# A graph and MLP kernel: more segment sums in two float32r parts, other waits for the first gathers of the second direction, another spread of sums over the mixer's turns

### What is the reference?

```python
def _typed_pass(feat, W, bias, src_idx, dst_idx, etypes, norm_per_edge, n):
    proj = jnp.einsum('ni,rio->rno', feat, W)
    m = proj[etypes, src_idx] + bias
    m = m * norm_per_edge[:, None]
    return segment_sum(m, dst_idx, num_segments=n)
...
m_forward = _typed_pass(feat, Wf, forward_bias, src, dst, etypes, norm_f, n)
m_backward = _typed_pass(feat, Wb, backward_bias, dst, src, etypes, norm_b, n)
s = feat @ loop_weight
s = s + s + self_bias
return s + m_forward + m_backward
...
x = x + gnn(xn) + mixer(xn)
x = x + ffn(layernorm(x))
```

### What does the change do?

Four things are done. Forward sums from `WIDE` (286) to 399 all go in two parts, the even ones too (57 more). Every odd sum of the second direction from `M4E` up to the last gathered tile goes in two parts (98 more), with four buffers of its own; ScalarE makes the high part three sums ahead among the gelus, VectorE the low part two ahead. Gathers 16 to 31 wait for the gather 16 places back to land and, in the second direction, for the sum that frees the ring buffer, and no longer for a sum of their own direction. The first eight turns of the row stage take eight sums each, and the other 17 the rest (before, all 25 took six on average).

```diff
--- before.py
+++ after.py
@@ -23,6 +23,7 @@
 UNITS = PAIRS + TX - 2 * PAIRS
 EPS = 1e-5
 ARENA, OHS = 34780, 8
+HM, ML = 4, 7312
 HB, XL, XT = 6, 12 * C + 240, 12
 HALF = 1563
 
@@ -140,6 +141,8 @@
             scope.clear()
             nc.all_engine_barrier()
 
+        with nc.sbuf_tensor("arena_lead", [P, ML], f32), nc.sbuf_tensor("halves_mlp", [P, HM * (2 * C + 2)], f32r) as half_m:
+            pass
         arena = sb("arena", ARENA)
         with nc.sbuf_tensor("x_lead", [P, XL], f32), nc.sbuf_tensor("halves", [P, HB * (2 * C + 2)], f32r) as half_t:
             pass
@@ -729,9 +732,21 @@
         msg = [ar(R2 + j * W, W) for j in range(RING)]
         msg_ones = ar(R2, RING * W).rearrange("p (j w) -> p j w", w=W)[:, :, C]
         oh = [onehot[:, j * P:(j + 1) * P] for j in range(OHS)]
-        hi = [half_t[:, j * (C + 2):(j + 1) * (C + 2)] for j in range(HB)]
-        hi_ones = half_t[:, 0:HB * (C + 2)].rearrange("p (j w) -> p j w", w=C + 2)[:, :, C:C + 2]
-        lo = [half_t[:, HB * (C + 2) + j * C:HB * (C + 2) + (j + 1) * C] for j in range(HB)]
+
+        def half_buffers(x, n):
+
+            w = C + 2
+            return ([x[:, j * w:(j + 1) * w] for j in range(n)], [x[:, n * w + j * C:n * w + (j + 1) * C] for j in range(n)],
+                    x[:, 0:n * w].rearrange("p (j w) -> p j w", w=w)[:, :, C:w].bitcast(f32))
+        hi, lo, hi_ones = half_buffers(half_t, HB)
+        hi_m, lo_m, hi_m_ones = half_buffers(half_m, HM)
+        assert IDXF <= ML and ML + HM * (2 * C + 2) <= STG0
+
+        def parts(n):
+
+            i = rank[n]
+            return (hi[i % HB], lo[i % HB]) if n < TE else (hi_m[i % HM], lo_m[i % HM])
+
         msg_all = ar(R2, RING * W)
         acc = [ar(ACCF, NT * W), ar(R1, NT * W)]
         NARROW, SEG = (1, 6, 7), (2, 3, 6, 7)
@@ -749,9 +764,9 @@
 
             d, j = divmod(m, EC)
             if GS <= j < RING:
-                G.wait(s_sm, d * TE + j - GS + 1)
-            elif m >= RING:
-                G.wait(s_sm, last_step(m - RING) + 1)
+                e.wait_ge(s_ga[m % GS], 16 * (m // GS))
+            if m >= RING:
+                e.wait_ge(s_sm, last_step(m - RING) + 1)
             e.indirect_dma_start(msg[m % RING][:, 0:C], None, table[d], bass.IndirectOffsetOnAxis(
                 ap=idx[d][:, j:j + 1], axis=0)).then_inc(s_ga[m % GS], 16)
 
@@ -785,15 +800,15 @@
             if user[n] is not None:
                 e.wait_ge(s_ac, user[n] + 1)
             if n in rank:
-                i = rank[n]
-                e.wait_ge(s_lo, i + 1)
-                pe.matmul(ps[sum_bank(n)][:, 0:C + 2], oh[n % OHS], hi[i % HB], start=True, stop=False)
-                pe.matmul(ps[sum_bank(n)][:, 0:C], oh[n % OHS], lo[i % HB], start=False, stop=True).then_inc(s_sm, 1)
-                place.pop(n)
+                high, low = parts(n)
+                e.wait_ge(s_lo, rank[n] + 1)
+                pe.matmul(ps[sum_bank(n)][:, 0:C + 2], oh[n % OHS], high, start=True, stop=False)
+                pe.matmul(ps[sum_bank(n)][:, 0:C], oh[n % OHS], low, start=False, stop=True).then_inc(s_sm, 1)
+                place.pop(n, None)
             else:
                 pe.matmul(ps[sum_bank(n)][:, 0:W], oh[n % OHS].bitcast(f32), msg_all[:, ds(place.pop(n), W)],
                           start=True, stop=True).then_inc(s_sm, 1)
-            if n % 4 == 1 and n + 3 < 2 * TE:
+            if n % 4 == 1 and n + 3 < 2 * TE and not all(i in rank for i in range(n + 3, n + 7)):
                 load_places(n + 3)
 
         def sums(e, lo, hi):
@@ -814,30 +829,35 @@
 
         def load_halves(eng, at, n):
 
+            t = n % TE
             _, v = nc.values_load_multi_w_load_instructions(
-                placei[0][0:1, n:n + 4], engines=(eng.engine,), min_val=0, max_val=(RING - 1) * W,
+                placei[n // TE][0:1, t:t + 4], engines=(eng.engine,), min_val=0, max_val=(RING - 1) * W,
                 skip_runtime_bounds_check_because="edge_places takes the tile modulo RING before it multiplies by W")
             at.update((n + i, x) for i, x in enumerate(v) if n + i in rank)
 
         def high_half(e, n):
 
-            i = rank[n]
-            if n % 4 == 1:
-                load_halves(act, high_at, n - 1)
-            for m in range(n - 1, n + 1):
+            d, j = divmod(n, TE)
+            if n not in high_at:
+                load_halves(act, high_at, n - n % 4)
+            for m in range(d * EC + j - 1, d * EC + j + 1):
                 e.wait_ge(s_ga[m % GS], 16 * (m // GS + 1))
-            if i >= HB:
-                e.wait_ge(s_sm, split[i - HB] + 1)
-            act.activation(hi[i % HB][:, 0:C], msg_all[:, ds(high_at.pop(n), C)], ACT.Copy).then_inc(s_hi, 1)
+            before = sharing(n)
+            if before is not None:
+                e.wait_ge(s_sm, before + 1)
+            act.activation(parts(n)[0][:, 0:C], msg_all[:, ds(high_at.pop(n), C)], ACT.Copy).then_inc(s_hi, 1)
 
         def low_half(e, n):
 
-            i = rank[n]
-            if n % 4 == 1:
-                load_halves(vec, low_at, n - 1)
-            e.wait_ge(s_hi, i + 1)
-            vec.tensor_tensor(lo[i % HB], msg_all[:, ds(low_at.pop(n), C)], hi[i % HB][:, 0:C],
-                              ALU.subtract).then_inc(s_lo, 1)
+            high, low = parts(n)
+            if n not in low_at:
+                load_halves(vec, low_at, n - n % 4)
+            e.wait_ge(s_hi, rank[n] + 1)
+            vec.tensor_tensor(low, msg_all[:, ds(low_at.pop(n), C)], high[:, 0:C], ALU.subtract).then_inc(s_lo, 1)
+
+        def split_in(lo, hi):
+
+            return [n for n in range(lo, hi) if n in rank]
 
         def load_columns(n):
 
@@ -862,7 +882,7 @@
                 if n % 4 == 3 and n + OHS - 3 < 2 * TE:
                     onehots(n + OHS - 3, sum_bank(n))
 
-        LEFT = 40
+        LEFT, FIRST_TURNS = 40, 8
 
         def work_upto(s):
             return 6 * min(s, SORTED) + 5 * max(0, s - SORTED)
@@ -872,9 +892,6 @@
 
         def halves_upto(s, ahead):
             return min(TE - LEFT, forward_upto(s + 1) + ahead) if s >= 4 else 0
-
-        split = [n for n in range(TE - LEFT) if n % 2 == 1]
-        rank = {n: i for i, n in enumerate(split)}
 
         WIDE = forward_upto(SORTED + 1)
 
@@ -888,8 +905,18 @@
 
         M1E, KME, M2E, MCE, M3E, M4E = (TE + n for n in (111, 123, 162, 169, 215, 220))
 
+        split = [n for n in range(TE - LEFT) if n % 2 == 1 or n >= WIDE]
+        split_m = [n for n in range(M4E, TE + EC) if n % 2 == 1]
+        rank = {n: i for i, n in enumerate(split + split_m)}
+
+        def sharing(n):
+
+            mine, count = (split, HB) if n < TE else (split_m, HM)
+            i = mine.index(n)
+            return mine[i - count] if i >= count else None
+
         def rows_upto(t):
-            return TE - LEFT + (M1E - TE + LEFT) * t // NT
+            return TE - LEFT + FIRST_TURNS * min(t, 8) + (M1E - TE + LEFT - 8 * FIRST_TURNS) * max(0, t - 8) // (NT - 8)
 
         def keys_upto(t):
             return KME + (M2E - KME) * t // NT
@@ -1080,7 +1107,7 @@
                 nc.gpsimd.memset(acc[0], 0.0).then_inc(s_zf, 1)
                 e.wait_ge(s_pj, SLOTS)
                 nc.gpsimd.memset(msg_ones, 1.0).then_inc(s_ones, 1)
-                nc.gpsimd.memset(hi_ones.bitcast(f32), 1.0).then_inc(s_ones, 1)
+                nc.gpsimd.memset(hi_ones, 1.0).then_inc(s_ones, 1)
                 e.wait_ge(s_post, 1)
                 for h in range(4):
                     e.wait_ge(s_td[h], 16 * NT)
@@ -1303,9 +1330,8 @@
                         edge_slots(1)
                         for j in range(3):
                             V.link(vec.memset(zk[j][:, C:W], 1.0))
-                    for n in range(halves_upto(s - 1, 2), halves_upto(s, 2)):
-                        if n in rank:
-                            low_half(e, n)
+                    for n in split_in(halves_upto(s - 1, 2), halves_upto(s, 2)):
+                        low_half(e, n)
                     add_sums(e, forward_upto(s), forward_upto(s + 1))
 
                 def loop_added(t):
@@ -1392,6 +1418,7 @@
                     if t >= EARLY:
                         add_sums(e, attn_upto(t), attn_upto(t + 1))
                 late_rest(EARLY, NT, 4)
+                vec.memset(hi_m_ones, 1.0)
                 add_sums(e, M3E, M4E)
 
                 def degrees(d):
@@ -1414,15 +1441,24 @@
                         V.mark(vec.scalar_tensor_tensor(xt, rb[d], whas[:, ds(t, 1)], xt, ALU.mult, ALU.add))
                     V.join()
 
+                def add_with_halves(lo, hi):
+
+                    for n in range(lo, hi):
+                        for m in split_in(n + 2, n + 3):
+                            low_half(e, m)
+                        add_sums(e, n, n + 1)
+
+                for n in split_in(M4E, M4E + 2):
+                    low_half(e, n)
                 e.wait_ge(s_bi, 32)
                 e.wait_ge(s_ac, TE)
                 e.wait_ge(s_la, NT)
```

(21 more changed lines are left out.)

### What does the profiler show before the change?

How to read it: one execution, slowest core, us unless ns; L and a number is a source line. 1 busy time by engine, 2 the same in 40 slices (tenths; PEclk the granted TensorE clock), 3 DMA queues, 4 the chain that set the end, 5 groups by cost and what they waited for, 6 DMA issues and landing times.

```text
span 2046.9 us, 28553 instructions
## 1 busy us (share of the span) xinstructions
PE 1939.1 (95%) x8235; PEld 1335.0 (65%) x8235; DVE 1217.6 (59%) x2687; ACT 680.3 (33%) x1462; POOL 973.2 (48%) x967
## 2 busy tenths in 40 slices
PE   7999999999999999999898889999999399999998
PEld 3446544455555555555555567888888388888897
DVE  4999991068888887655787668555558711111111
ACT  2333333333333333445322222222223722222243
POOL 0000001067777777776467777777762023333332
PEclk9999999999999999999999899999997699999999
DMA  8332235466666666778455554333332754544573
GB/s 296 147 154 99 102 150 213 192 194 199 201 188 199 198 199 197 224 222 262 131 151 164 149 164 137 105 101 98 98 88 83 270 170 111 127 119 117 132 199 73
DMA packets 135875, 328.74 MB, mean 161 GB/s; under 512 B 24592, under 2 KB 66864, under 8 KB 134448
## 3 DMA queue, kind: packets, MB, share of 16 engines
q1 hardware_dynamic: 81744, 201.34, 26.9%
q0 software_dynamic: 50688, 123.79, 24.2%
q10 hardware_dynamic: 3296, 1.80, 0.3%
HBM read 198.13 MB, written 128.71 MB: 160 GB/s over the span
## 4 chain that ended last, share of the span: by engine, by line
PE 78%; DVE 8%; DMA 6%; issue 3%; POOL 3%; ACT 2%; DVEq 1%; SPq 0%; ACTq 0%; POOLq 0%
PE bank L696 28%; PE bank L794 11%; PE bank L2057 10%; PE bank L2068 9%; PE bank L1986 4%; PE bank L1977 4%; DMA arena<-table_bwd,arena 2%; PE bank L603 2%; POOL arena L755 2%; DVE arena L859 2%; PE bank L1915 1%; DMA arena<-table_fwd,arena 1%; PE bank L790 1%; DVE arena L415 1%; PE bank L791 1%
## 5 line engine op out<-in xcount | busy, mean ns | idle before, releaser
L696 PE MATMUL bank<-arena,work 128*128 128x512 f32 x1600 | 733.6, 595 | 2.3 <-ACT arena L689 1.2
L859 DVE TENSOR_TENSOR arena<-arena,bank 128x257 f32 x880 | 369.8, 420 | 241.3 <-PE bank L794 147.8
L755 POOL DMA_INDIRECT arena<-table_fwd,arena x416 | 412.2, 991 | 141.3 <-issue 91.1
L755 POOL DMA_INDIRECT arena<-table_bwd,arena x416 | 399.2, 960 | 160.8 <-PE bank L794 85.5
L696 PEld LDWEIGHTS bank<-arena,work 128*128 128x128 f32 x1600 | 292.2, 190 | 274.4 <-issue 262.9
L794 PE MATMUL bank<-arena,onehot 128*128 x1360 | 403.2, 393 | 25.8 <-DMA arena<-table_bwd,arena 15.2
L689 ACT ACTIVATE arena<-bank 128x512 f32<-128x512 f32 x400 | 239.0, 598 | 496.7 <-PE bank L696 492.8
L794 PEld LDWEIGHTS bank<-arena,onehot 128*128 128x128 f32 x1360 | 239.1, 193 | 107.0 <-issue 84.6
L1593 DVE TENSOR_TENSOR xn<-bank,work 128x256 f32<-128x256 f32 x56 | 23.8, 425 | 321.5 <-PE bank L2068 321.5
L1801 ACT ACTIVATE arena<-bank,work 128x256 f32<-128x256 f32 (+1 forms) x280 | 120.6, 431 | 283.8 <-PE bank L2057 277.1
L1114 POOL DMA_INDIRECT out<-xn,work x56 | 89.5, 1598 | 249.4 <-DVE xn L199 181.2
(11 more groups left out here) (331 smaller groups left out, 1931.0 us busy)
## 6 DMA issues: line engine op xcount, KB each, us to landing
table_fwd<-arena SPq DMA_DIRECT2D x100, 512.0 KB, 2.7
table_bwd<-arena SPq DMA_DIRECT2D x100, 512.0 KB, 3.2
arena<-in_W SPq DMA_DIRECT2D x35, 1024.0 KB, 5.8
arena<-in_W SPq DMA_DIRECT2D x2, 4096.0 KB, 13.3
arena<-table_fwd,arena POOLq DMA_INDIRECT x416, 3.3
arena<-table_bwd,arena POOLq DMA_INDIRECT x416, 2.8
work<-x_transposed SPq DMA_DIRECT2D x50, 128.0 KB, 3.6
mix_rows<-arena SPq DMA_DIRECT2D x25, 256.0 KB, 2.5
```

The costliest lines, as they stand in the source:

```text
L696: last = pe.matmul(ps[4 + s % 2][:, :], xT[t % 2][:, k * P:(k + 1) * P], ar(W_off[d] + k * 4096 + c * 512, 512), start=(k == 0), stop=(k = ...
L755: e.indirect_dma_start(msg[m % RING][:, 0:C], None, table[d], bass.IndirectOffsetOnAxis(ap=idx[d][:, j:j + 1], axis=0)).then_inc(s_ga[m % ...
L859: vec.tensor_tensor(to, to, ps[sum_bank(n)][:, 0:W], ALU.add).then_inc(s_ac, 1)
```

### How fast was the old version?

| | |
|---|---|
| median of 3 runs | 2046.67 us (2046.28 to 2047.42) |
| profiled execution, its own time | 2048.9 us |
| span of its profile | 2046.9 us |
| TensorE (PE) busy | 1939.1 us, 95% |
| VectorE (DVE) busy | 1217.6 us, 59% |
| ScalarE (ACT) busy | 680.3 us, 33% |
| GpSimd (POOL) busy | 973.2 us, 48% |
| mean granted TensorE clock | 0.976 |

### What happened to the run time?

New time over old: 0.9926, so faster.

The changed kernel takes 2032.1 us (median of 8 runs, 2028.3 to 2036.19) against 2046.97 us for the kernel before (median of 8): ratio 0.9926, 95% interval 0.9915 to 0.9938, so 15 us or 0.74% faster. The profiled execution has a span of 2029.5 us, which is 17.4 us less than the span before; the terms that are read from the two traces add up to that and not to the 15 us of the medians.

A forecast was written before the change was run, and what follows sets the result against it. GpSimd, starting gathers, and TensorE were taken to set the pace in turn. Gains of 18 (second direction's start), 9 (late forward) and 14 (MLP) make 41 us, less 1 for new waits: 2006.7 us, predicted 2006, range 1993 to 2024.

The forecast's parts named there:

- the price of a sum: On TensorE a float32 sum costs 0.43 us and a two-part sum 0.23, so each conversion saves 0.20 us.
- the first term: Start of the second direction: new waits and eight sums a turn recover most of GpSimd's 20.5 us idle, counted 18 us.
- The MLP, 14 us forecast: MLP: 98 conversions save TensorE 20 us; GpSimd's gathers allow 10 us, turns' own waits a little more; counted 14 us.
- Late forward: Late forward: 57 converted sums save 11 us on TensorE, counted 9 as GpSimd at 1.25 us per gather is close behind.
- The way it could have ended slower: Halves make TensorE wait for gathers in some 250 slots and steps, over 0.2 us beyond savings: about 2055 us, chance 0.04.
- The 1 us that the forecast took off for new waits: Whole change: 1 us taken off the summed gain of 41 us for new waits.

### Why was the prediction wrong?

The forecast was faster, 2006 us in a range of 1993 to 2024; it was 2032.1, against 2046.97 before. The direction and the price of a sum were right, the gain of 41 us was too large. (A gather fetches one tile; the sum with it is the product on TensorE that needs the tile.) The main cause of the measured gain is the MLP: putting its 98 odd sums back into float32 alone costs 11.0 of the 15 us. What is missing is mostly the first term: the forecast expected 18 us from GpSimd's idle time at the start of the second direction, and in the traces sums 399 to 660, where it would show, gave 4.3.

1. **The price of a sum: right.** The forecast took 0.43 us for a float32 sum and 0.23 for one in two parts. After the change a projection slot with two sums takes 2.19 us where it took 2.38.

2. **The MLP, 14 us forecast, 12.8 in the traces: right in size.** The forecast let the cadence of gathers on GpSimd, 1.25 us each at best, cap the 20 us that TensorE saves: 10 us from that, and 4 for the turns' own waits. In the kernel before 53 of the MLP's 191 gathers start after more than 0.35 us of idle time, where 0.30 is usual, because they wait for a sum; after the change none does, and 60 us in the middle of it hold 48 gathers where they held 46. The cap is there: with gathers of 64 rows, 0.05 us cheaper, the same change gains 16.9 us in the MLP. The split is another than forecast: the gathers themselves go through in 7.6 us less, and the other 5 come from their lead over the sums, which changes from 5.4 to 10.0 us over the MLP before and from 6.2 to 5.8 after.

   GpSimd's waits for TensorE over 1275 to 1515 us, first the kernel before, then the changed one (total us, times, longest us):

```profile
POOL arena L755 <- PE bank L794: 35.0, 83, 1.1
```

```profile
POOL arena L770 <- PE bank L809: 7.3, 24, 0.3
POOL arena L770 <- PE bank L806: 7.0, 23, 0.3
```

3. **GpSimd's idle time at the start of the second direction, 18 us forecast: this is the step that failed.** The forecast took two stretches, 15.35 and 5.17 us, for time lost to the waits of gathers 16 to 31, which new waits and more sums in early turns would give back. Only the first was that. The second stood ahead of gather 32, whose wait is not changed, and that is where the idle time is now, 19.45 us in one piece. With the old waits put back alone the kernel takes 2032.08 us, so no gain of the new ones can be measured. The cause is the ring of 32 buffers: gather 32 of this direction reuses a buffer that sum 464 (the 25th of this direction) may still read, so GpSimd can run freely only up to there, whatever it does before. What counts is when sum 464 comes; VectorE adds it at 1034.5 us before and 1027.6 after. From the start of gather 32 to sum 660, the first of the MLP's, all six kernels with whole gathers take 242.6 to 244.3 us.

   The forecast never priced sum 464: it gave eight sums a turn and did not add up VectorE's passes in such a turn. Before, two turns with twelve sums take 13.0 us, 1.09 us a sum; after, a turn of eight takes 8.3 us, 1.04 us a sum, so eight sums a turn hardly come faster than six. With six sums a turn put back alone, the new waits kept, the kernel took 2033.21 us. Here is VectorE in part of a turn in the changed kernel (L879 adds a sum to the accumulator, L781 makes one-hot matrices):

```profile
987.98 0.42 DVE L879 TENSOR_TENSOR arena<-arena,bank 128x257 f32 x1
988.60 0.42 DVE L879 TENSOR_TENSOR arena<-arena,bank 128x257 f32 x1 [0.21 <-DVE arena L879]
988.94 0.68 DVE L781 TENSOR_TENSOR onehot<-bank,arena 128x512 fp32r<-128x512 f32 x1
989.60 0.42 DVE L879 TENSOR_TENSOR arena<-arena,bank 128x257 f32 x1
```

   and TensorE waiting for it in the same turn:

```profile
988.53 0.70 PE L809 MATMUL bank<-arena,onehot 128*128 x2 [0.73 <-DVE arena L879]
989.77 0.70 PE L809 MATMUL bank<-arena,onehot 128*128 x2 [0.54 <-DVE onehot L781]
```

   In this turn of 8.3 us (on TensorE from 982.00 to 990.30 us) VectorE is busy 6.9 us, and between additions it often waits 0.21 us for its own last one. Taking three passes (1.03 us) out of VectorE's eight early turns brought them, from the third on, from 8.2 to 8.4 us each down to 7.2 to 7.9, gather 32 forward by 3.4 us counted from sum 399, and the kernel to 2026.78 us, 5.3 us less by the medians and 3.3 in the traces from sum 399 on. The stretch from sum 399 to 472 shortened by 7.1 us in the change, and sums 472 to 660 gave 2.7 back, because they run near GpSimd's cadence: 188 gathers at 1.25 us are 235 us, measured 234.3.

4. **Late forward (sums 286 to 399 of the first direction), 9 us forecast, 3.1 in the trace: mis-sized.** The forecast saw that gathers were close behind and took 2 of 11 us off. In the kernel before these 113 sums take 141.9 us, 1.256 us each, and 113 gathers at 1.25 us take 141 us: the two limits stood within 1 us of each other. What the change gained there came all from GpSimd's lead over the sums, and not from faster gathers: gathers 286 to 399 start over 145.1 us before and 145.8 after. Over the stretch the lead of a gather over the addition of its sum falls from 12.7 to 5.7 us, where it fell from 12.0 to 8.8 in the kernel before. In five executions with this late forward the stretch took 138.8 to 141.1 us, a gain of 0.8 to 3.1 us. With gathers of 64 rows, 0.05 us cheaper, the change gains 7.5 us there and the kernel before gains nothing. GpSimd's timeline in this stretch of the changed kernel:

```profile
884.29 0.95 POOL L770 DMA_INDIRECT arena<-table_fwd,arena  x1 [0.30 <-issue]
885.54 0.95 POOL L770 DMA_INDIRECT arena<-table_fwd,arena  x1 [0.30 <-PE bank L806]
886.79 0.95 POOL L770 DMA_INDIRECT arena<-table_fwd,arena  x1 [0.30 <-issue]
```

   The gathers follow each other with 0.30 us between, for whatever reason is named. That is how GpSimd looks here when it has no time left, although its busy share is 76% (105.89 of 138.80 us). The Trainium skill, in "Perfetto Trace Analysis", section "What "DMA-bound" means", says that an issuing engine whose track is solid with DMA slices is bound by descriptor generation and not by moving data; this trace agrees that issuing is the limit, if the 0.30 us between slices are counted in, but no run separates the making of descriptors from the rest of an issue.

5. **The way it could have ended slower**, the high and low parts making TensorE wait for gathers in each of some 250 places by over 0.2 us more than they save, did not come: TensorE waited 8.0 us in all for low parts of forward sums. The 1 us that the forecast took off for new waits can't be told apart in these traces.

### What carries over to other kernels?

Price a saving against the next limit over the whole stretch, not against one slot: divide the stretch by its items and compare with the smallest distance at which the second engine ever works (here 1.256 us a sum against 1.25 us a gather). An idle stretch that a wait ends is no gain in itself; ask what the next item waits for once this wait is gone (here the ring, 16 gathers further on), and then what sets the pace of that. Before more work is put into a turn, add up every engine's passes in the turn; the engine with the small share over the kernel may be full there.

### What did the runs show of the hardware that was not expected?

A gather costs GpSimd nearly the same for 64 rows as for 128: most take 0.90 against 0.95 us, with 0.30 us between in both. The Trainium skill, in "DMA: Bandwidth & Descriptors", section "Anatomy of one DMA — SWDGE (gpsimd) path", calls descriptor generation a small part of a DMA's fixed time, and says that many descriptors can be made before they cost more. The slope here agrees (0.05 us for 64 rows). What these runs add is the rest on the issuing engine: by those two row counts an estimate of 1.15 us a gather that does not depend on the rows. How much of it is descriptor generation no run shows.

Some gathers last 1.0 to 1.2 us instead of 0.95. In the changed kernel between 808 and 950 us 22 of 111 last over 1.0 us, and all 22 overlap VectorE's subtraction for a low part, which reads both inputs from SBUF; of the other 89, 67% do. In the kernel before it was 10 of 111, with the subtraction on half as many of these sums. The Trainium skill, in "SBUF — State Buffer", section "SBUF: two separate sides", says that a VectorE instruction with two SBUF inputs and a GpSimd instruction that reads SBUF lock each other out of a shared port. The overlap fits that, but it was not isolated: of gathers 32 to 187 of the second direction, where no such subtraction runs, 13 of 156 last over 1.0 us too. The mean gather between 808 and 950 us lasted 0.978 us after and 0.959 before, about 2 us over the stretch.
